# Decoder layer on one core: the cross-attention's projections as three one-pass products instead of one full-precision product

## The chip, the core and the metric

The kernel runs on one core of a Trainium2 chip. TensorE (PE) multiplies matrices, VectorE (DVE), ScalarE (ACT) and GpSimd (POOL) do the elementwise work, SyncE (SP) issues most DMAs; they run side by side and meet at semaphores. The metric is device time in microseconds (us) of one launch, as the median of several runs. Three runs of the kernel before took 409.7, 410.61 and 411.62 us, median 410.61.

## The reference

A pre-norm decoder layer over x of shape (8, 256, 256), all in float32:

```python
def reference(x, ctx, ...):
    x = x + retention(layernorm(x))          # q k^T * decay, times v; no softmax
    x = x + xattn(layernorm(x), ctx, ctx)    # the second attention: 16 heads of 16
    x = x + moe(layernorm(x))                # 16 experts, top-1, capacity 160
def xattn(query, key, value, wq, bq, wk, bk, wv, bv, wo, bo):
    q = query @ wq + bq;  k = key @ wk + bk;  v = value @ wv + bv
    scores = causal_mask(einsum('bqhd,bkhd->bhqk', q, k))
    attn = softmax(scores / 16)
    return einsum('bhqk,bkhd->bqhd', attn, v).reshape(B, S, D) @ wo + bo
```

## The kernel before

The eight batches are handled in four pairs of 512 tokens. There are three stretches. In the **retention** (`retention(p)` on each engine, p = 0 to 3) the rows of a pair are normalised (`apply1`), turned (`turn_rows`), split into a high and a low part (float32r, a format that TensorE takes in one pass) and multiplied in three products high*high, low*high, high*low (`PASSES`; `fold` and `values1`); `scores1` and `retain` finish the pair. A plain float32 product appears in the profile as two records per matmul, a one-pass product as one. DVE adds the result to x (`residual1`), takes the statistics for the second norm (`stats2`), POOL raises them to the power -1/2 (`norm2`), and DVE writes the normalised rows `xn2` (`apply2`). `retain(p-1)` comes on TensorE between `turn_rows(p)` and `fold(p)`.

The **second attention** needs q, k and v of a pair. Its projection is cut into ten pieces (`project(p, i)` on PE and ACT): pieces 0 and 1 turn `xn2`, 2 and 3 turn the context rows `cx`, 4 and 5 are q, 6 and 7 are k, 8 and 9 are v. Each fills one PSUM bank of 128x512 float32. ScalarE copies a turned piece out (L638) and writes the first bf16 part of q or k (L684); DVE forms the remainder (`rest`, L917, into `qk`), ScalarE rounds it to the second part (`middle`), DVE subtracts again (`split`, L924). DVE adds the value bias to v on its way into `va` (L935). Then SP copies the parts with 24 DMAs per pair into the stacked operands `qst` and `kst` (`stack_parts`, L380 and L385), and the first scores of the pair (`scores`, L1320) wait for all of them (`stack_in`).

Pair 0 is projected in one go at the end of `retention(2)` (`FIRST_PROJECTED`), with banks 2 and 3 in turn; the others are spread over numbered steps T. A batch has twelve steps; T = 0 to 23 hold the scores of batches 0 and 1 together with the pieces of pair 1 (at `PIECES` = 0, 2, 4, 6, 8, 10, 13, 15, 18, 20), T = 24 to 47 those of batches 2 and 3 with pair 2, T = 48 to 71 of batches 4 and 5 with pair 3. In each step DVE takes the maxima of one score bank (`maxima`, L946 and L950); three banks are in use, so TensorE may be three steps ahead. After twelve steps the maxima are turned (`maxima_turned`, L1339) and DVE writes them as `mrow` (`maxima_rows`, L958, L959), which SP copies (L391). The pairs 2 and 3 use one bank (7) for all their pieces, pair 1 two. Every engine's program is written out in order; no planner decides anything. The **experts** follow, and the change does not touch them.

## Time and profile before

| what | us |
|---|---|
| median of three runs | 410.61 |
| the profiled execution: its own time | 412.82 |
| its span | 411.1 |
| busy: PE, DVE, ACT, POOL | 373.1, 272.5, 179.1, 141.7 |
| the span ends with | experts from about 275 on |

The page also follows the chain of work that ended last: 61% of the span on it is TensorE's, 15% DVE's, 8% DMA, 6% SP's issuing, 3% POOL's. A row of a timeline or of the chain gives start, duration, engine, line and what is written from what, with a count; in a timeline the brackets give how long the engine had stood still before and what released it. The line L638 is a helper through which all of ScalarE's plain copies go.

### The profile page before, as it was taken

The page shows a single profiled execution, that of the slowest core. Times are in us where ns is not written, and L with a number is a line of the kernel's source. Part 1 is how long each engine was busy: PE and PEld are TensorE (multiplying, and loading weights), DVE is VectorE, ACT ScalarE, POOL GpSimd, SP SyncE. Part 2 cuts the span into 40 slices and gives each one's busy share as a digit, 9 for nine tenths or more (in the row PEclk, how much of TensorE's full clock was granted, in tenths as well). Part 3 has the DMA queues.
Part 4 walks back from the last instruction along what each step waited for, and adds up shares of the span by engine and source line. Part 5 has one row for each costly group of instructions (what it writes and reads, how often), then busy time and mean ns, then how long its engine had stood idle before and what let it go on. Part 6 is the DMA issues. An engine that isn't in the chain of part 4 may idle for free.

```text
span 411.1 us, 8803 instructions
## 1 busy us (share of the span) xinstructions
PE 373.1 (91%) x3362; PEld 308.5 (75%) x3362; DVE 272.5 (66%) x688; ACT 179.1 (44%) x355; POOL 141.7 (34%) x256
## 2 busy tenths in 40 slices
PE   8898999978799989998898887889899999999993
PEld 7787858745565667567676565789889989989991
DVE  3769866888557878678878525756557746665650
ACT  3221342234465638565655655134435334533430
POOL 4585503024233656435457452701110111011101
PEclk9999999999899999999999989999999999999998
DMA  7984057366410570047101006159999979887000
GB/s 227 352 220 113 4 160 195 73 245 178 128 51 3 159 204 31 27 125 227 44 28 53 30 23 231 64 174 383 370 343 325 310 246 316 294 296 234 27 11 6
DMA packets 61023, 67.10 MB, mean 163 GB/s; under 512 B 13237, under 2 KB 55799, under 8 KB 60981
## 3 DMA queue, kind: packets, MB, share of 16 engines
q1 hardware_dynamic: 58372, 62.19, 48.4%
q0 software_dynamic: 1728, 3.85, 2.7%
q8 instruction: 27, 0.44, 0.4%
q10 hardware_dynamic: 880, 0.50, 0.4%
q14 instruction: 16, 0.12, 0.1%
HBM read 43.04 MB, written 9.51 MB: 128 GB/s over the span
## 4 chain that ended last, share of the span: by engine, by line
PE 61%; DVE 15%; DMA 8%; SPq 6%; issue 4%; POOL 3%; ACT 2%; ACTq 0%; POOLq 0%; DVEq 0%
PE bank L1569 14%; PE bank L1296 6%; PE bank L1587 6%; DMA region_q<-slots 5%; PE bank L1382 4%; PE bank L1602 4%; PE bank L1591 3%; DVE mx L950 3%; PE bank L1440 2%; PE bank L1361 2%; PE bank L1302 2%; DMA bo_s<-in_L_xattn_bo_dram 2%; PE bank L1320 2%; DVE parts L924 2%; PE bank L1428 1%
## 5 line engine op out<-in xcount | busy, mean ns | idle before, releaser
L532 POOL TENSOR_SCALAR_AFFINE_SELECT pT<-pT 128x256 f32<-128x256 f32 (+1 forms) x96 | 46.4, 492 | 50.5 <-ACT pT L697 49.5
L697 ACT ACTIVATE pT<-bank 128x512 f32<-128x512 f32 x96 | 55.3, 597 | 18.2 <-PE bank L1361 9.9
L612 POOL DMA_INDIRECT out_dram<-region_q x20 | 19.5, 974 | 118.9 <-DVE region_q L1128 105.6
L791 ACT ACTIVATE hT_high<-bank 128x384 fp32r<-128x384 f32 (+1 forms) x48 | 21.9, 456 | 68.1 <-PE bank L1569 68.1
L950 DVE TENSOR_REDUCE mx<-bank 128x2 f32<-128x512 f32 x64 | 42.3, 682 | 1.5 <-PE bank L1327 1.2
L1150 DVE SCALAR_TENSOR_TENSOR hT_low<-bank,hT_high 128x384 fp32r<-128x384 f32 (+1 forms) x48 | 24.6, 512 | 27.8 <-ACT hT_high L791 27.7
L1569 PE MATMUL bank<-xdT,region_k 128*128 128x160 f32 x256 | 36.1, 299 | 0.0
L1569 PEld LDWEIGHTS bank<-xdT,region_k 128*128 128x128 f32 x256 | 35.1, 190 | 0.0
L1587 PE MATMUL bank<-w_high,hT_high 128*128 128x256 f32 x128 | 34.1, 293 | 0.0
L1587 PE MATMUL bank<-w_low,hT_high 128*128 128x256 f32 x128 | 32.7, 283 | 0.0
L638 ACT ACTIVATE oT<-bank 128x256 f32<-128x256 f32 (+1 forms) x41 | 17.1, 417 | 32.2 <-PE bank L1382 30.8
L1382 PE MATMUL bank<-pT,region_v 128*32 128x128 f32 (+1 forms) x512 | 28.4, 341 | 0.1
L946 DVE TENSOR_REDUCE mx<-bank 128x4 f32<-128x512 f32 x32 | 21.8, 680 | 7.8 <-PE bank L1320 7.8
L1361 PE MATMUL bank<-region_q,region_k 98*128 98x256 bf16 x128 | 24.9, 279 | 1.2 <-ACT pT L697 1.2
L1587 PEld LDWEIGHTS bank<-w_low,hT_high 128*128 128x128 f32 x128 | 24.5, 192 | 0.0
L1587 PEld LDWEIGHTS bank<-w_high,hT_high 128*128 128x128 f32 x128 | 24.4, 191 | 0.0
L1591 PE MATMUL bank<-w_high,hT_low 128*128 128x256 f32 x128 | 23.1, 283 | 0.0
L1382 PEld LDWEIGHTS bank<-pT,region_v 128*32 128x32 f32 x512 | 13.6, 111 | 12.0 <-issue 5.5
L1325 PE MATMUL bank<-region_k,region_q 96*128 96x128 bf16 x128 | 22.0, 223 | 0.1
L1327 PE MATMUL bank<-region_k,region_q 128*128 128x128 bf16 x128 | 21.9, 222 | 0.0
L568 POOL DMA_INDIRECT slots<-rec,slot_u x16 | 16.9, 1059 | 13.6 <-DMA region_q<-slots 8.0
L984 DVE TENSOR_TENSOR w_low<-region_k,w_high 128x1024 fp32r<-128x1024 f32 x12 | 14.2, 1221 | 8.1 <-ACT w_high L638 8.1
(211 smaller groups left out, 933.6 us busy)
## 6 DMA issues: line engine op xcount, KB each, us to landing
region_k<-in_L_ffn_w_dram SPq DMA_DIRECT2D x14, 1024.0 KB, 7.6
region_w<-in_L_ffn_w_dram SPq DMA_DIRECT2D x7, 1024.0 KB, 7.5
region_v<-in_L_ffn_w_dram SPq DMA_DIRECT2D x7, 1024.0 KB, 6.2
region_q<-parts SPq DMA_DIRECT2D x48, 128.0 KB
region_k<-parts SPq DMA_DIRECT2D x48, 128.0 KB
region_q<-in_L_ffn_w_dram SPq DMA_DIRECT2D x4, 1024.0 KB, 10.1
slots<-blank SPq DMA_DIRECT2D x1, 2600.0 KB, 15.3
region_q<-slots SPq DMA_DIRECT2D x20, 130.0 KB, 3.9
```

The lines of the kernel that those rows point to most:

```text
L532: pool.affine_select(out=view, in_=view, compare_op=ALU.is_ge, fill=0.0, base=0, pattern=[[0, heads], [1, P]], channel_multiplier=-1).then ...
L697: act.activation(pT[:, n % 6, :], bank[2 + n % 2], ACT.Exp, scale=1.0 / D ** 0.5).then_inc(exp_ok, 1)
L791: act.activation(hT_parts[0][:, f, :], hidden_rows[:, :, 0:P], ACT.Relu).then_inc(h_high_ok, 1)
L950: dve.tensor_reduce(mx[:, b % 2, 1, h:h + 2], SCORE_BANK[n % 3].rearrange("p (h k) -> p h k", h=2), AX, ALU.max).then_inc(s_max, 1)
L1150: dve.scalar_tensor_tensor(out=hT_parts[1][:, f, :], in0=hidden_rows[:, :, 0:P], scalar=0.0, in1=hT_parts[0][:, f, :].bitcast(F32), op0=AL ...
L1296: last = pe.matmul(piece_bank(p, i), (wq_p, wk_p)[which][:, k, g].rearrange("p d h -> p (d h)"), (xT, cT)[which][:, k, :], start=(k == 0), ...
L1325: pe.matmul(dst[:, i * S:i * S + P], qst[0:KS, p % 2, h, o + P:o + S], kst[0:KS, p % 2, h, o:o + P], start=True, stop=True)
L1361: last = pe.matmul(dst[:, i * S:(i + 1) * S], kst[0:KM, p % 2, h, o:o + P], qst[0:KM, p % 2, h, o:o + S], start=True, stop=True)
L1382: last = pe.matmul(dst, lhs, rhs, start=(kt_ == 0), stop=(kt_ == 1), skip_group_check=True)
L1569: last = pe.matmul(bank[1 + f // 3][:, (f % 3) * CAP:(f % 3 + 1) * CAP], w1_s[e % WR][:, k, f * P:(f + 1) * P], xdT[:, k, e % (2 * J), :], ...
L1587: pe.matmul(dst, hT_parts[0][:, f, :], w2_parts[part][:, e % 2, f, :], start=(f == 0 and part == 0), stop=False)
L1591: last = pe.matmul(dst, hT_parts[1][:, f, :], w2_parts[0][:, e % 2, f, :], start=False, stop=(f == FT - 1))
```

## The change

Three things change. (1) The projections of the second attention no longer multiply float32 once, but high and low parts in three one-pass products, as the retention does. The turned rows are written by ScalarE as high parts, and DVE subtracts them from the bank to get the low parts (`low_rows`, four per pair, each a 128x512 operation); `project` on PE waits for them (`rows_low`). The weights are split too: POOL's regrouping copies of wq and wk now give the high parts, and a new `weights_low` on POOL forms the other high part and all low parts in `retention(1)`, ahead of `norm2(0)`. The bias additions of `xs` (`bias_residual`) are shifted from p = 1 and 2 to p = 2 and 3. (2) The context rows are loaded into the buffer `qk`, so the load of the next pair's rows moves from piece 4 to the end of `stack_parts`. (3) The value bias is not added to v any more: since the weights of a softmax sum to one, bv @ wo is added to the output bias once. TensorE turns bv (`turn_values_bias`), multiplies it in `retention(1)` (`fold_values_bias`), DVE adds it to `bo_s`, and `retain(0)` waits for that (`bvo_ok`). v is now a plain copy of a whole bank, by ScalarE.

```diff
@@ POOL
+            def weights_low():
+                pool.tensor_copy(wv_parts[0], wv_s[:]).then_inc(perm_ok, 1)
+                for n, (which, k, g, of) in enumerate(by_heads):
+                    pool.wait_ge(perm_ok, n + 1)
+                    pool.tensor_tensor(wqk_parts[which][1][:, k, g], of,
+                                       wqk_parts[which][0][:, k, g].bitcast(F32), ALU.subtract).then_inc(w_low_ok, 1)
+                pool.wait_ge(perm_ok, 2 * KD * G + 1)
+                pool.tensor_tensor(wv_parts[1], wv_s[:], wv_parts[0].bitcast(F32), ALU.subtract).then_inc(w_low_ok, 1)
...
                 if p + 1 < PAIRS:
                     norm1(p + 1)
+                if p == 1:
+                    weights_low()
                 if p >= 1:
                     norm2(p - 1)
...
-                if 1 <= p <= 2:
-                    bias_residual(p - 1)
+                if 2 <= p <= 3:
+                    bias_residual(p - 2)
@@ ScalarE, project
+                    copy(va[:, p % 2, 2 * (i - 8):2 * (i - 8) + 2, :, 0:DH],
+                         piece_bank(p, i).rearrange("p (j h w) -> p j h w", j=2, h=H)).then_inc(pj_act, 1)
@@ DVE, retention
+                if p == 1:
+                    dve.wait_ge(bvo_pe, 1)
+                    dve.tensor_tensor(bo_s[:], bo_s[:], bank[2][:, D:2 * D], ALU.add).then_inc(bvo_ok, 1)
@@ DVE
-            def project(p, i):
-                if i >= 8:
...
+            def low_rows(p, i):
+                dve.wait_ge(pj_act, 10 * p + i + 1)
+                parts_T = (rows_T, ctx_T)[i // 2]
+                dve.tensor_tensor(parts_T[1][:, i % 2, :], piece_bank(p, i), parts_T[0][:, i % 2, :].bitcast(F32),
+                                  ALU.subtract).then_inc(rows_low, 1)
...
+                if piece_at(T - 1) and piece_at(T - 1)[1] < 4:
+                    low_rows(*piece_at(T - 1))
@@ SP
-                if i == 4 and p + 1 < PAIRS:
-                    sp.wait_ge(pj_pe, 10 * p + 4)
-                    sp.dma_start(cx[:], ctx_v[:, TPP * (p + 1):TPP * (p + 2), :]).then_inc(c_in[p + 1], 16)
...
+                if n == 2 * G - 1 and p + 1 < PAIRS:
+                    sp.dma_start(cx, ctx_v[:, TPP * (p + 1):TPP * (p + 2), :]).then_inc(c_in[p + 1], 16)
@@ PE
+            def fold_values_bias():
+                pe.wait_ge(bvT_ok, 1)
+                pe.wait_ge(gwT_ok, 1)
+                for k in range(KD):
+                    last = pe.matmul(bank[2][:, D:2 * D], oT2[:, 0, k, :], wo_s[:, k, :], start=(k == 0), stop=(k == KD - 1))
+                last.then_inc(bvo_pe, 1)
...
-                    pe.wait_ge(gwT_ok, 1)
+                    pe.wait_ge(bvo_ok, 1)
...
-                        last = pe.matmul(piece_bank(p, i), (wq_p, wk_p)[which][:, k, g].rearrange("p d h -> p (d h)"),
-                                         (xT, cT)[which][:, k, :], start=(k == 0), stop=(k == KD - 1))
+                        for a, b in PASSES:
+                            last = pe.matmul(piece_bank(p, i), wqk_parts[which][a][:, k, g].rearrange("p d h -> p (d h)"),
+                                             (rows_T, ctx_T)[which][b][:, k, :], start=(k == 0 and a == b),
+                                             stop=(k == KD - 1 and b == 1))
```

How this stands on the engines at three places. First POOL between `retention(0)` and `retention(2)`. Before, from the first `xT` of `retention(1)` on:

```order
L510 TENSOR_TENSOR xT<-xT_high,xT_low 128x512 x2
L475 TENSOR_SCALAR vare<-mv 128x4
L476 TENSOR_TENSOR rstd<-vare,mhalf 128x4
L475 TENSOR_SCALAR vare<-mv 128x4
L476 TENSOR_TENSOR rstd<-vare,mhalf 128x4
L496 TENSOR_TENSOR xs<-xs,bo_s 128x256 x4
L510 TENSOR_TENSOR xT<-xT_high,xT_low 128x512 x2
```

And now the same place:

```order
L477 TENSOR_SCALAR vare<-mv 128x4
L478 TENSOR_TENSOR rstd<-vare,mhalf 128x4
L513 CAST wv_high<-region_w 128x512
L516 TENSOR_TENSOR wq_low<-region_w,wq_high 128x128 x4
L516 TENSOR_TENSOR wk_low<-region_w,wk_high 128x128 x4
L519 TENSOR_TENSOR wv_low<-region_w,wv_high 128x512
L477 TENSOR_SCALAR vare<-mv 128x4
L478 TENSOR_TENSOR rstd<-vare,mhalf 128x4
L525 TENSOR_TENSOR xT<-xT_high,xT_low 128x512 x2
```

Ten operations stand between the first `rstd` (norm1 of pair 2) and the second (norm2 of pair 0), and the four bias additions behind it are gone from here.

Second, TensorE from the last product of `scores1(0)` to the first of `fold(1)`. Before:

```order
L1187 MATMUL bank<-cst,gw_c 128x16 x2
L1194 MATMUL bank<-cst,region_q 128x128 x8
L1256 MATMUL bank<-region_q 128x256 x2
L1258 MATMUL bank<-region_q 128x256
...
L1212 MATMUL bank<-xT_high,gram_high 128x512
```

Now, where L1213 turns bv, L1220 is bv @ wo and L1289 and L1291 are `retain(0)`:

```order
L1213 MATMUL bank<-cst,bv_s 128x128 x2
L1227 MATMUL bank<-cst,region_q 128x128 x8
L1220 MATMUL bank<-wo_s,oT 128x256 x2
L1289 MATMUL bank<-region_q 128x256 x2
L1291 MATMUL bank<-region_q 128x256
...
L1245 MATMUL bank<-xT_high,gram_high 128x512
```

Four small matmuls are new, and `retain(0)` now stands behind a product whose result DVE has to add first.

Third, DVE in the first steps T of the attention, from the residual of pair 3 to the first `mrow`. Before:

```order
L861 TENSOR_TENSOR xs<-xs,bank 128x256 x4
L950 TENSOR_REDUCE mx<-bank 128x2
L946 TENSOR_REDUCE mx<-bank 128x4
L950 TENSOR_REDUCE mx<-bank 128x2 x2
L946 TENSOR_REDUCE mx<-bank 128x4
L950 TENSOR_REDUCE mx<-bank 128x2
L835 BN_STATS stats<-xs 128x6 x4
L839 BN_AGGR mv<-stats 128x2 x4
L950 TENSOR_REDUCE mx<-bank 128x2
```

Now:

```order
L884 TENSOR_TENSOR xs<-xs,bank 128x256 x4
L956 TENSOR_TENSOR rows_low<-bank,rows_high 128x512
L969 TENSOR_REDUCE mx<-bank 128x2
L965 TENSOR_REDUCE mx<-bank 128x4
L956 TENSOR_TENSOR rows_low<-bank,rows_high 128x512
L969 TENSOR_REDUCE mx<-bank 128x2 x2
L956 TENSOR_TENSOR ctx_low<-bank,ctx_high 128x512
L965 TENSOR_REDUCE mx<-bank 128x4
L969 TENSOR_REDUCE mx<-bank 128x2
L858 BN_STATS stats<-xs 128x6 x4
L862 BN_AGGR mv<-stats 128x2 x4
L956 TENSOR_TENSOR ctx_low<-bank,ctx_high 128x512
```

Four subtractions of 128x512 stand between the maxima, each in the step behind its piece.

## Rows read from the trace of the kernel before

**Rows 1.** The chain of waits: start us, us, what, with its count.
```profile
37.92 1.21 DVE xT_low L888 x2
...
50.14 7.31 PE bank L1296 x16
57.45 3.62 PE bank L1302 x16
...
64.80 2.76 PE bank L1212 x12
67.56 2.87 PE bank L1222 x24
...
119.63 1.72 PE bank L1296 x4
```

**Rows 2.** Timeline of the retention; start us, us, engine, line, operation, count, idle before.
```profile
10.04 1.27 POOL L504 TENSOR_TENSOR wv_low<-region_w,wv_high 128x512 fp32r<-128x512 f32 x1 [2.08 <-ACT wv_high L638]
...
23.39 1.03 PE L1256 MATMUL bank<-region_q 128*128 128x256 f32 x4
...
25.80 0.59 PE L1212 MATMUL bank<-xT_high,gram_high 128*128 128x512 f32 x1
...
34.18 0.23 POOL L475 TENSOR_SCALAR vare<-mv 128x4 f32<-128x4 f32 x1 [3.31 <-DVE mv L839]
34.49 1.04 POOL L476 TENSOR_TENSOR rstd<-vare,mhalf 128x4 f32<-128x4 f32 x1
...
35.72 2.20 DVE L847 TENSOR_SCALAR xn<-xs,mv,rstd 128x256 f32<-128x256 f32 x4
...
36.27 2.92 POOL L496 TENSOR_TENSOR xs<-xs,bo_s 128x256 f32<-128x256 f32 x4 [0.73 <-DVE xn L847]
```

**Rows 3.** Timeline of the projection of pair 0.
```profile
48.57 2.20 DVE L847 TENSOR_SCALAR xn<-xs,mv,rstd 128x256 f32<-128x256 f32 x4
...
52.16 0.69 ACT L684 ACTIVATE parts<-bank,cols 128x512 bf16<-128x512 f32 x1 [1.59 <-PE bank L1296]
...
54.60 0.75 DVE L917 SCALAR_TENSOR_TENSOR qk<-bank,cols,parts 128x512 f32<-128x512 f32 x1 [0.96 <-ACT parts L684]
...
55.98 1.83 SPq L385 DMA_DIRECT2D region_q<-parts  x3
```

**Rows 4.** Timeline where SP's stacking ends and a pair's scores begin.
```profile
68.31 1.89 SPq L385 DMA_DIRECT2D region_k<-parts  x3
...
72.89 0.39 PE L1320 MATMUL bank<-region_k,region_q 128*128 128x128 bf16 x4
...
88.93 1.22 SPq L391 DMA_DIRECT2D region_q<-mrow  x2
...
106.11 1.91 SPq L385 DMA_DIRECT2D region_k<-parts  x3
...
109.82 0.40 PE L1320 MATMUL bank<-region_k,region_q 128*128 128x128 bf16 x4 [2.24 <-DMA region_k<-parts]
```

**Rows 5.** Busy time by stretch: PE, PEld, DVE, ACT, POOL; PE clock, DMA share, GB/s.
```profile
77.40:88.00 10.60, 9.06 (x89) 6.49 (x88) 9.90 (x22) 4.64 (x8) 1.27 (x2) 1.00 0.88 280
```

**Rows 6.** Timeline of steps T = 27 and 28, pair 2.
```profile
114.97 0.69 DVE L946 TENSOR_REDUCE mx<-bank 128x4 f32<-128x512 f32 x1 [2.02 <-PE bank L1320]
...
115.45 0.60 PE L1292 MATMUL bank<-cst,cx 128*128 128x128 f32 x4
```

**Rows 7.** Timeline of steps T = 38 to 48, pair 2.
```profile
133.65 0.60 SPq L342 DMA_DIRECT2D region_q<-zero_b  x1
...
145.38 1.99 PE L1302 MATMUL bank<-wv_s,cT 128*128 128x256 f32 x8 [1.14 <-DVE region_v L935]
...
149.65 1.90 SPq L385 DMA_DIRECT2D region_k<-parts  x3
...
153.38 0.38 PE L1320 MATMUL bank<-region_k,region_q 128*128 128x128 bf16 x4
```

**Rows 8.** Stretch of TensorE alone: us, busy, granted clock, DMA share, GB/s.
```profile
110.80:114.20 3.40, 3.40 (x25) 0.51 0.02 5
```

More of the change, by code:

```diff
@@ L95, in decoder_layer, with weight_parts @@
         ones_b = sb("ones_b", [P, P], BF16)
-        wq_s = sb("wq_s", [P, KD, D])
-        wk_s = sb("wk_s", [P, KD, D])
-        wv_s = sb("wv_s", [P, KD, D])
         wo_s = sb("wo_s", [P, KD, D])
-        wq_p = sb("wq_p", [P, KD, G, DH, HG])
-        wk_p = sb("wk_p", [P, KD, G, DH, HG])
+        def weight_parts(name, shape):
+            return tuple(stack.enter_context(nc.sbuf_tensor(f"{name}_{part}", shape, F32R))[:]
+                         for part in ("high", "low"))
+        wqk_parts = (weight_parts("wq", [P, KD, G, DH, HG]), weight_parts("wk", [P, KD, G, DH, HG]))
+        wv_parts = weight_parts("wv", [P, KD, D])
         gw_s = sb("gw_s", [E, D])
@@ L143, in decoder_layer @@
         pr = cut([2, 3 * P])
+        gw_c = cut([D], rows=E)
         again(0)
@@ L204, in at, with in_parts @@
                 return attention.enter_context(nc.sbuf_tensor(name, shape, dt))
-            xT = at("xT", [P, KD, PT])
-            cT = at("cT", [P, KD, PT])
+            def in_parts(name):
+                return tuple(attention.enter_context(nc.sbuf_tensor(f"{name}_{part}", [P, KD, PT], F32R))[:]
+                             for part in ("high", "low"))
+            rows_T, ctx_T = in_parts("rows"), in_parts("ctx")
             qk = at("qk", [P, G, PT])
@@ L516, in retention @@
                 if p == 0:
[L517 to L524 removed]
+                    pool.wait_ge(wb_in, 16 * 3)
+                    for which, k, g, of in by_heads:
+                        pool.tensor_copy(wqk_parts[which][0][:, k, g], of).then_inc(perm_ok, 1)
+                if 2 <= p <= 3:
+                    bias_residual(p - 2)
             def select(b, u, j):
@@ L1188, in turn_gates, with turn_values_bias @@
                 last.then_inc(gwT_pe, 1)
+            def turn_values_bias():
+                pe.wait_ge(wo_in, 16 * 3)
+                for k in range(KD):
+                    last = pe.transpose(bank[3][:, k * P:(k + 1) * P], bv_s[:, k * P:(k + 1) * P], ident)
+                last.then_inc(bvT_pe, 1)
+            def fold_values_bias():
+                pe.wait_ge(bvT_ok, 1)
+                pe.wait_ge(gwT_ok, 1)
+                for k in range(KD):
+                    last = pe.matmul(bank[2][:, D:2 * D], oT2[:, 0, k, :], wo_s[:, k, :], start=(k == 0), stop=(k == KD - 1))
+                last.then_inc(bvo_pe, 1)
             def turn_rows(p):
@@ L1301, in project @@
                         for k in range(KD):
-                            last = pe.matmul(piece_bank(p, i)[:, j * D:(j + 1) * D], cT[:, k, t * P:(t + 1) * P],
-                                             wv_s[:, k, :], start=(k == 0), stop=(k == KD - 1), skip_group_check=True)
+                            for a, b in PASSES:
+                                last = pe.matmul(piece_bank(p, i)[:, j * D:(j + 1) * D],
+                                                 ctx_T[a][:, k, t * P:(t + 1) * P], wv_parts[b][:, k, :],
+                                                 start=(k == 0 and a == b), stop=(k == KD - 1 and b == 1),
+                                                 skip_group_check=True)
                 last.then_inc(pj_pe, 1)
```

86 lines of the change are left out of this document (41 added, 45 removed).

## The prediction

> **What bounds the kernel now.** I read the page first for which engine the last chain of waits runs through, then the chain itself in order of time, then the timelines of the places where the chain leaves TensorE, and last the busy time by stretch. What matters is that the edited code lies in stretches with different limits. From the start to about 73 us there is the retention with the projection of pair 0 at its end, a hand-over between TensorE, ScalarE, DVE and POOL with little slack. From 77.4 to 88.0 us DVE is busy 9.90 of 10.60 us [rows 5]: TensorE waits for the maxima there. From 88.9 on SP issues DMAs without a pause until the last stack transfer is in and the scores of batch 2 start at 109.82, after TensorE stood 2.24 us [rows 4]. In pairs 2 and 3 TensorE and DVE set the pace for the first fourteen steps, and then SP's row of DMAs and TensorE arrive together [rows 7]. The experts, from about 275 us, are not touched and can only start later or earlier. So a shorter product is worth something only where TensorE ends last, and each new operation of DVE or POOL is to be priced where it stands.
>
> **What the products give.** Before, the four q and k pieces of pair 0 take 7.31 us together and the two v pieces 3.62; spread out, one q piece takes 1.72 [rows 1]. The retention shows the new kind: twelve one-pass products 128x512 take 2.76 us and twenty-four of 128x256 take 2.87 [rows 1]. A q or k piece is then six of the first, 1.38 us, a v piece twelve of the second, 1.44. Saved: 1.72 - 1.38 = 0.34 a q or k piece, 1.81 - 1.44 = 0.37 a v piece, so 2.1 us a pair and 8.4 in all, if all of it reached the end.
>
> **Retention.** *The value bias.* `retain(0)` ran from 23.39 to 25.80 us [rows 2] while ScalarE and DVE split the next pair's rows, so it hid their work. It now waits for bv @ wo (on TensorE ahead of it) and for DVE, which adds it only after its two subtractions for pair 1 (0.6 us each, 1.21 for two [rows 1]). I reckon the start of `retain(0)` at 25.75, and `fold(1)` 2.4 us later than before. That alone moves DVE's end of `retention(1)` by some 1.5 us, from 35.72 [rows 2] to 37.2, since DVE had stood still there before, waiting for the `norm1(2)` of a late POOL, and that wait takes up the rest.
> *The weights.* POOL stood idle for 3.31 us before `norm2(0)`, from 30.87 to 34.18 [rows 2]. `weights_low` now goes in there: a copy of 128x512, eight subtractions of 128x128 and one of 128x512. The last costs 1.27 like L504; four of 128x256 took 2.92, 0.73 each [rows 2], so on a line through both sizes 128x128 costs 0.46, and the copy is at most 1.27. The trace has neither kind in this shape. Bounds: from a quarter of 1.27 each and a free ride of the copy (8 x 0.32 + 1.27 = 3.8) to 0.73 each (8 x 0.73 + 2 x 1.27 = 8.4); I take 8 x 0.46 + 0.9 + 1.27 = 5.8. The `norm1(2)` ahead of it ends about 1.3 later, at 32.2. `norm2(0)` takes 1.35 (34.18 to 35.53 [rows 2]), so its result comes at 32.2 + 5.8 + 1.35 = 39.3. DVE's `apply2(0)`, ready at 37.2, waits until 39.3, and queued behind it on DVE are the subtractions of pair 2, for which `fold(2)` waits. DVE was already the last there: it went from `apply2` at 35.72 through L888, which ends at 37.92 + 1.21 = 39.13 [rows 1, 2], to `fold(2)`. So `fold(2)` moves by 39.3 - 35.7 = **3.6 us** (at the bounds 1.6 and 6.2). The bias additions that leave p = 1 don't help: POOL did them after the rstd. In p = 3 they fall into idle time.
> The Trainium skill, "GPSIMD Engine Reference", section Specifications, says that GpSimd shares its SBUF interfaces with VectorE and meets contention from DVE instructions with two SBUF inputs or in a two-port mode; the group of four above, 0.73 each, stood beside DVE's own `xn` work, so no clean price of the same operation is there to compare, and the rule would push `weights_low` towards its upper bound, and the sum with it from 9.0 to 11.6.
>
> **Pair 0.** The low parts queue on DVE behind `apply2(1)`, which ends at 48.57 + 2.20 = 50.8 [rows 3] (all times on the scale of before). Pieces 2 and 3 use the banks of 0 and 1 and must wait for their subtractions: 51.4, then 0.5 for the turning, 0.6 for ScalarE's copy, 0.6 for DVE. Piece 4 starts at about 53.3, where before it started at 50.14 [rows 1]. From there on two banks alternate, and each needs 1.38 (product) + 0.69 (ScalarE) + 0.75 (rest) [rows 3] and handing over, 2.9 for two pieces or 1.46 a piece against 1.83 before, so the late start of 3.2 is only partly made up: q, k and v end near 62.4 instead of 61.07. SP is worse off. Its unbroken row of DMAs starts with the first split part at 55.98 [rows 3], now about 58.3, and takes to 68.31 + 1.89 = 70.2 [rows 4], now 72.5; the last lands 1.8 us later (106.11 + 1.91 = 108.02 against 109.82 [rows 4]), at 74.3. The scores started at 72.8 [rows 4] and now at 74.5: **1.7 us** (bounds 1.0, where only TensorE's 1.3 counts and some is made up, and 2.5). The context rows of pair 1 are issued right behind and are wanted some 6 us later; I cost that load at nothing, hidden behind the end of the retention.
>
> **Pair 1.** DVE has 0.7 us of idle time in 10.6 [rows 5] and gets four subtractions of 0.6, in the first one a wait for ScalarE of 0.3: **2.7 us** until `mrow`, from which SP's chain starts (88.93 [rows 4]). Bounds 1.7 (all idle time used) and 3.1. Behind it SP has 27 DMAs to issue whatever TensorE does, so the shorter products and the v copies that DVE loses give nothing back.
>
> **Pairs 2 and 3.** In T = 24 to 38 three q and k pieces save 3 x 0.34 = 1.0. But all pieces use one bank, and a low part is done only after the maxima of the step behind its piece. Take piece 2: TensorE turned it at 115.45, DVE's maxima for T = 27 ran 114.97 to 115.66 [rows 6], and the subtraction needs 0.6 more, so piece 2 comes 0.9 later; pieces 1 and 4 come 0.3 later by the same count. 1.5 - 1.0 = 0.5 us lost in pair 2 and the same in pair 3: **1.0 us** (bounds -2.0, no wait at all, and +3.0, where DVE's 2.4 a pair all show). In T = 38 to 48 the v copies and products save TensorE about 2.2, a wait of 1.14 for DVE among it [rows 7]. SP, however, issues from 133.65 to 149.65 + 1.90 = 151.55 without a pause, its last transfer lands 1.8 later at 153.35, and the scores started at 153.38 [rows 7]: TensorE would only wait for it. I take 0.
>
> **The sum.** 3.6 + 1.7 + 2.7 + 1.0 = 9.0 us slower. Against the profiled execution's 412.8 that is 421.8; the median of the runs shown, 410.6, lies 2.2 below that execution, so I forecast a median of 419.6 us. The ends of the terms add up to +2.3 and +14.8.
>
> **Rivals.** *Small costs (B).* The same mechanism with the low prices: POOL's products cheap or quick enough to be ready with DVE (1.6), pair 0 by TensorE alone (1.0), DVE's idle time used (1.7), nothing lost or won later: +4.3, 414.9. For it: two of my terms are a few tenths from being hidden. Against: the waits stand in the written order.
> *The clock falls (C).* In my account TensorE stands still for 3 us ahead of `fold(2)` and for most of 48.6 to 53.3 in pair 0. After the wait of 2.24 us at 109.82 the granted clock was 0.51 for 3.40 us [rows 8], that is 1.2 instead of 2.4 GHz, which costs half of it, 1.7 us. One such fall gives 421.3, two 423.0. Against it: one fall does not tell what the next gap brings, and short products run in the second one. The Trainium skill, "TensorE: Matmul & The Clock Gate", section HAM oscillation, says that waits for data between bursts let TensorE fall back to half its clock, each time anew; by that rule both new gaps would be paid, and rows 8 agree for the one gap they show.
> *Faster (D).* If SP's transfers of pairs 2 and 3 are not what ends at T = 48 and 72, the savings pass: 2 x 2.2 there and 2 x 1.0 ahead of it, 6.4 gained, and with retention at 1.6, pair 0 at 1.0 and DVE's copies of pair 1 in gaps the sum turns to some -3.0, 407.6. The point from which it decides is whether the last stack transfer lands over 1 us ahead of TensorE; at 153.35 against 153.38 it does not, and SP has as many DMAs to issue as before.
> *No difference (E).* Half of D against B, 410 to 412.
>
> **Chances.** Forecast 0.48 (416.5 to 422.5), B 0.22, C 0.13, D 0.08, E 0.09. Half a per cent, 2.1 us, is about what a measurement of this kernel can tell from no change. Slower: the forecast, C and most of B, 0.80; same: E and the foot of B, 0.11; faster: D and a tail of E, 0.09. The range 412.5 to 424.5 leaves out D, most of E and the upper end of the sum.
>
> **What would show it.** `wv_high` to the second rstd on POOL should take 7 us and be followed by `xn2` on DVE, with an idle time of about 2 us released by POOL; L1220's sum should release `retain(0)`; TensorE should reach pair 0's first q product 7 to 8 us later than 50.14; the first `mrow` should come at 97 instead of 88.5; from 110 on the distance between the first scores of pairs 1, 2 and 3 should be as before within 1 us. It is wrong if `apply2(0)` does not wait for POOL, if DVE finds gaps for the low parts, or if the scores at T = 48 and 72 come sooner than 43 us after those before them.

## The result, and the profile after

The changed kernel takes 430.8 us (median of four runs, 428.7 to 431.7) against 410.15 (409.6 to 411.6): 1.048 times the time before, 95% interval 1.044 to 1.052. The forecast was 419.6 (412.5 to 424.5): the sign is right, the size is not; 20.7 us were lost where I had worked out 9. In the profiled executions the spans are 430.0 and 411.1; before's execution lay 2.7 above its median, after's 0.9, and this is why the traces show 18.9 of the 20.7. An execution now and then takes over 1.5% longer than the fastest of its kernel; this happened in e5, e8 and e9, and their times below are medians of the others.

The same landmarks in the two traces, with the forecast's terms beside them:

| landmark | before | after | lost in the stretch | forecast |
|---|---|---|---|---|
| `fold(2)` starts | 39.17 | 42.01 | 2.8 | 3.6 |
| first scores, T = 0 | 72.89 | 81.58 | 5.9 | 1.7 |
| T = 24 | 109.82 | 121.93 | 3.4 | 2.7 |
| T = 48 | 153.38 | 167.22 | 1.7 | 0.5 |
| T = 72 | 197.15 | 216.44 | 5.5 | 0.5 |
| end of the span | 411.1 | 430.0 | -0.4 | 0 |

**Retention.** The timeline of POOL, DVE and TensorE, to be held against [rows 2] (columns as there; L516 and L519 are `weights_low`, L870 is `apply2`, L1245 `fold`):

```profile
32.20 0.61 POOL L513 CAST wv_high<-region_w 128x512 fp32r<-128x512 f32 x1
32.77 2.13 POOL L516 TENSOR_TENSOR wq_low<-region_w,wq_high 128x128 fp32r<-128x128 f32 x4
36.75 1.27 POOL L519 TENSOR_TENSOR wv_low<-region_w,wv_high 128x512 fp32r<-128x512 f32 x1
38.30 1.04 POOL L478 TENSOR_TENSOR rstd<-vare,mhalf 128x4 f32<-128x4 f32 x1
39.38 1.38 DVE L870 TENSOR_SCALAR xn<-xs,mv,rstd 128x256 f32<-128x256 f32 x4 [1.34 <-POOL rstd L478]
...
42.01 0.50 PE L1245 MATMUL bank<-xT_high,gram_high 128*128 128x512 f32 x1 [1.05 <-DVE xT_low L911]
```

This is the picture that was forecast: `weights_low` from 32.2 to 38.0, 5.8 us, and DVE waiting for the rstd behind it. Two things are not. The four xn take 1.38 us, not the 2.20 of [rows 2], where POOL's bias additions followed them. And beside the first half of `weights_low` DVE's other normalisation (`apply1`) takes 2.36 us where before it took 1.38, at a place where DVE then waits for POOL in any case:

```profile
32.16 2.36 DVE L852 TENSOR_SCALAR region_q<-xs,mv,rstd 128x256 f32<-128x256 f32 x4 [0.59 <-POOL rstd L478]
```

**Pair 0.** The same view at its projection, to be held against [rows 3]:

```profile
51.30 2.91 POOL L499 TENSOR_TENSOR xs<-xs,bo_s 128x256 f32<-128x256 f32 x4
51.42 2.95 DVE L870 TENSOR_SCALAR xn<-xs,mv,rstd 128x256 f32<-128x256 f32 x4
54.28 1.28 DVE L956 TENSOR_TENSOR rows_low<-bank,rows_high 128x512 fp32r<-128x512 f32 x2
55.07 1.73 PE L1324 MATMUL bank<-cst,qk 128*128 128x128 f32 x8 [3.67 <-issue]
57.36 0.77 PE L1329 MATMUL bank<-rows_high,wq_high 128*128 128x512 f32 x1 [0.57 <-issue]
57.93 0.63 PE L1329 MATMUL bank<-rows_high,wq_low 128*128 128x512 f32 x1
58.36 0.63 PE L1329 MATMUL bank<-rows_low,wq_high 128*128 128x512 f32 x1
...
62.67 0.39 PE L1329 MATMUL bank<-ctx_high,wk_low 128*128 128x512 f32 x1
62.90 0.40 PE L1329 MATMUL bank<-ctx_low,wk_high 128*128 128x512 f32 x1
```

Three things to see. The same four xn now take 2.95 us, beside four additions of POOL that start with them; before, at this place, the first of them waited for the first xn:

```profile
49.12 2.91 POOL L496 TENSOR_TENSOR xs<-xs,bo_s 128x256 f32<-128x256 f32 x4 [0.74 <-DVE xn L847]
```

TensorE stands still for 3.67 us before the context rows. And its products then start 0.43 us apart, where from 62.4 on they start 0.23 apart: the clock is at 1.2 GHz instead of 2.4. The busy times by stretch (columns as in [rows 5]) say the same, and again 120 us later:

```profile
48.00:61.00 13.00, 8.76 (x41) 7.05 (x40) 8.88 (x21) 2.97 (x5) 4.18 (x6) 0.78 0.00 0
174.00:186.00 12.00, 9.66 (x79) 7.60 (x83) 7.75 (x21) 5.34 (x13) 5.34 (x12) 0.72 0.04 14
```

**Pair 3.** The timeline there, T = 50 to 55, the greatest surprise:

```profile
170.79 0.60 ACT L652 ACTIVATE rows_high<-bank 128x512 fp32r<-128x512 f32 x1 [0.37 <-PE bank L1324]
...
172.99 0.19 DVE L1035 COPY logits<-bank 128x32 f32<-128x32 f32 x1 [0.39 <-PE bank L1491]
...
174.49 0.15 DVE L1055 SCALAR_TENSOR_TENSOR gsm<-top,rec 128x2 f32<-128x2 f32 x1
174.56 0.68 DVE L956 TENSOR_TENSOR rows_low<-bank,rows_high 128x512 fp32r<-128x512 f32 x1
...
175.34 1.09 PE L1324 MATMUL bank<-cst,qk 128*128 128x128 f32 x4 [1.93 <-issue]
```

The high part of piece 1 is there at 171.39. DVE subtracts at 174.56: first it does the routing visit of batch 1 (L1035 to L1055), which itself waits for TensorE. Only then may TensorE turn piece 2, after 1.93 us of standing still, and it does so at 1.2 GHz: the four transposes take 1.09 us, in e1 below 0.63. Before, TensorE turned the same piece 5.3 us after the first scores of the pair, with no idle time ahead of it; now it is 8.1 us:

```profile
158.71 0.60 PE L1292 MATMUL bank<-cst,cx 128*128 128x128 f32 x4
```

Pieces 2 and 3 meet the next visits in the same way.

### The profile page after: what moved, and what is told of

It is laid out like the page before. It is cut to its first block, busy times and chain, and to the rows that moved or that the text cites. A ratio compares the mean times of both kernels' runs of the same rounds, so it can differ in the third digit from the quotient of the medians.

```text
span 430.0 us, 8985 instructions
## 1 busy us (share of the span) xinstructions
PE 375.9 (87%) x3432; PEld 320.6 (75%) x3432; DVE 278.9 (65%) x689; ACT 184.8 (43%) x364; POOL 146.9 (34%) x266
## 4 chain that ended last, share of the span: by engine, by line
PE 64%; DVE 12%; issue 6%; DMA 6%; SPq 4%; POOL 3%; ACT 3%; ACTq 0%; POOLq 0%; DVEq 0%
PE bank L1609 15%; PE bank L1627 7%; PE bank L1329 5%; PE bank L1419 4%; PE bank L1642 3%; PE bank L1631 3%; DMA region_q<-slots 2%; SPq L383 2%; PE bank L1477 2%; DVE mx L969 2%; PE bank L1324 2%; PE bank L1398 2%; PE bank L1357 2%; SPq L388 2%; PE bank L1394 2%
## 5 line engine op out<-in xcount | busy, mean ns | idle before, releaser
L1609 PE MATMUL bank<-xdT,region_k 128*128 128x160 f32 x256 | 36.1, 299 | 0.0
L1609 PEld LDWEIGHTS bank<-xdT,region_k 128*128 128x128 f32 x256 | 35.1, 190 | 0.0
L1364 PE MATMUL bank<-region_k,region_q 128*128 128x128 bf16 x128 | 22.7, 228 | 0.0
L1357 PE MATMUL bank<-region_k,region_q 128*128 128x128 bf16 x128 | 13.5, 232 | 9.4 <-DMA region_k<-parts 6.7
```

Of the source, the lines that this page charges most:

```text
L1357: last = pe.matmul(dst[:, i * P:(i + 1) * P], qst[:, p % 2, h, o:o + P], kst[:, p % 2, h, o:o + P], start=True, stop=True)
L1364: last = pe.matmul(dst[:, i * S + P:(i + 1) * S], qst[:, p % 2, h, o + P:o + S], kst[:, p % 2, h, o + P:o + S], start=True, stop=True)
L1609: last = pe.matmul(bank[1 + f // 3][:, (f % 3) * CAP:(f % 3 + 1) * CAP], w1_s[e % WR][:, k, f * P:(f + 1) * P], xdT[:, k, e % (2 * J), :], ...
```

## The experiments

Times are medians; each run's own kernel before lay at 410.0 to 410.9, and after at 430.8. Where a kernel's landmarks are given, they are read as in the table above.

### The order of DVE's low parts in the steps: e1

```diff
                     b, k = scored_at(T)
                     maxima(b, k // 3, k % 3)
+                if piece_at(T - 1) and piece_at(T - 1)[1] < 4:
+                    low_rows(*piece_at(T - 1))
...
                 for b, v in visits_at(T, DVE_VISITS, counts=COUNTS):
...
-                if piece_at(T - 1) and piece_at(T - 1)[1] < 4:
-                    low_rows(*piece_at(T - 1))
```

> The changed kernel with one move: in the steps of pairs 1 to 3 DVE does the subtraction for a piece's low part right behind the maxima of its step, ahead of the output visits, instead of behind them. Theory Q (the low parts queue behind visits): in the trace after, the low part of pair 3's piece 1 was ready to be done at 171.39, when ScalarE's copy ended, but DVE did it at 174.56 behind the routing visit, and TensorE stood still for 1.93 us before turning piece 2, again for 1.00 before the first q product, and ran at 1.2 GHz in between. Then the distance between the first scores of T = 48 and T = 72, 49.2 us after against 43.9 before, falls back to 44 to 45, the low part of piece 1 stands within 1 us of its copy, and the time is 4 to 5 us below 430.8: about 426. Theory W (my forecast's: each low part costs 0.3 to 0.9 wherever it stands, and the rest of the loss is the clock after waits for DMAs): within 1 us of 430.8, since the DMA waits ahead of T = 24 and T = 48 stay.

425.4 us (ratio to before 1.035, interval 1.030 to 1.041): 5.4 less. The stretch from T = 48 to 72 fell from 49.2 to 44.9; that of pair 2 stayed (45.2 against 45.3), and that of pair 1 grew from 40.4 to 41.5. Its timeline, same place:

```profile
171.12 0.60 ACT L652 ACTIVATE rows_high<-bank 128x512 fp32r<-128x512 f32 x1 [0.18 <-PE bank L1324]
...
172.84 0.68 DVE L956 TENSOR_TENSOR rows_low<-bank,rows_high 128x512 fp32r<-128x512 f32 x1
173.44 0.18 DVE L1035 COPY logits<-bank 128x32 f32<-128x32 f32 x1
...
173.63 0.63 PE L1324 MATMUL bank<-cst,qk 128*128 128x128 f32 x4
```

The subtraction stands ahead of the visit, TensorE turns the next piece when it ends, at full speed. Theory Q holds for pair 3, W falls.

### The weights' low parts: e2

```diff
-                if p == 1:
-                    weights_low()
                 if p >= 1:
                     norm2(p - 1)
+                if p == 1:
+                    weights_low()
```

> The changed kernel with POOL's subtractions for the weights' low parts (from the cast of wv to the last product) moved behind norm2(0) instead of ahead of it. Theory N (my forecast's retention term: apply2(0) waits for the second rstd behind those products): in the trace after, fold(2) starts at 42.01 instead of 39.17, 2.84 us later, and DVE's xn stands still 1.34 us for that rstd. Then fold(2) starts at 39.2 to 40.7 (the wait of retain(0) for the bias sum stays), and the time is 1.3 to 2.8 us below 430.8, 428.0 to 429.5. Theory R (the loss sits in retain(0), which waits for the bias sum and holds fold(1)): fold(2) stays at 41.5 or later, and the time is within 0.5 us of 430.8.

431.6, nothing gained, though `fold(2)` started at 40.84, 1.2 sooner. This is not the whole price of `weights_low`, for POOL now ran it beside the four xn, which took 2.21 us instead of 1.38:

```profile
37.38 2.21 DVE L870 TENSOR_SCALAR xn<-xs,mv,rstd 128x256 f32<-128x256 f32 x4
```

e8 and e12 below have the bias sum and no `weights_low`, and their `fold(2)` started at 39.70 and 39.47, 0.5 and 0.3 later than before. So of the 2.8 us some 2.3 were `weights_low`. Where the 1.2 of e2 went:

```profile
43.08 2.54 POOL L525 TENSOR_TENSOR xT<-xT_high,xT_low 128x512 f32<-128x512 f32 x2
...
45.89 1.04 POOL L478 TENSOR_TENSOR rstd<-vare,mhalf 128x4 f32<-128x4 f32 x1
46.96 1.38 DVE L852 TENSOR_SCALAR region_q<-xs,mv,rstd 128x256 f32<-128x256 f32 x4 [2.28 <-POOL rstd L478]
...
55.42 1.94 PE L1324 MATMUL bank<-cst,qk 128*128 128x128 f32 x8 [5.18 <-issue]
```

`weights_low` now ended at 43.1 and held up `norm1(3)` in POOL's queue; DVE waited 2.28 us for it and was no sooner at `apply2(1)`. TensorE, which was early, stood still for longer and turned the context rows at 55.42 (55.07 after). My expectation followed the gain only to `fold(2)`; neither of its theories named this.

### Leaving the low parts out: e4

The diff takes `low_rows` and the waits for `rows_low` out, and the products read the high part in place of the low one, so the low parts of the rows and of ctx are left out of the computation.

> The changed kernel without the sixteen subtractions that make the low parts of rows and ctx and without the waits for them; the three products read the high part in place of the low one, as many and as long as before. So the low parts of rows and ctx are left out of the computation. My forecast's terms for them: 1.7 in pair 0, 2.7 in pair 1 and 1.5 in each of pairs 2 and 3, 7.4 in all: 423.4. Theory Q+C (they make TensorE stand still, behind DVE's queue, and the clock falls in each gap): in pair 0 3 to 4 (scores(0) at 78 instead of 81.6), in pair 1 2.5 to 3.5, in pairs 2 and 3 together 7 (45.3 and 49.2 us between first scores, before 43.6 and 43.9): 12.5 to 14.5, so about 417. A theory in which SP's row of DMAs sets the end whatever DVE does would give only pair 0's and pair 1's part, 424 to 425.

413.0 (1.006, 1.003 to 1.009). The low parts cost 17.8 of the 20.7 us, more than any of the theories said. `fold(2)` started at 42.78, as late as in after, yet the scores at 75.37; the stretches were 37.4, 43.1 and 42.3 us (before 36.9, 43.6, 43.8). So without them the retention's loss stays and is nearly made up by shorter products. SP's row of DMAs did not set a floor at 43.6 in pairs 2 and 3, as I had thought (e16 below has 42.2 in pair 2).

### Shorter products: e5

```diff
-                        for a, b in PASSES:
...
+                        last = pe.matmul(piece_bank(p, i),
+                                         wqk_parts[which][0][:, k, g].rearrange("p d h -> p (d h)").bitcast(F32),
+                                         (rows_T, ctx_T)[which][0][:, k, :].bitcast(F32), start=(k == 0),
...
```

> The changed kernel with the products as before the change: one fp32 product of the high parts for each three one-pass ones; the low parts are still made and waited for, but not read (so their share is left out of the computation). It measures what the shorter products give in their new surroundings. By TensorE's busy time they save 0.34 a q or k piece and 0.37 a v piece, 8.4 us in all. Theory T (TensorE's time counts in pair 0 and in half of pairs 1 to 3): 433 to 436. Theory S (SP's and DVE's rows set the times of the scores, and the shorter products only lengthen TensorE's waits): within 1.5 us of 430.8. A third way, that the longer products cost all of the 8.4, gives 439.

434.3 (1.056, 1.051 to 1.061), theory T: of the 8.4 us that the products are shorter, some 3.5 reach the end. The profiled execution took 441.2, so no landmarks are read from it.

### The gap and the clock in pair 0: e3, e14, e6, e7

e3: `stay_warm(60, 0)` in `project(0, 2)`, ahead of its wait for the context rows:

> The changed kernel with 60 more warm products (128x128, bf16, result not used, into bank 0) on TensorE ahead of the turning of pair 0's context rows, where it stood still for 3.67 us. They take about 3.4 us at full clock and so leave the order and the waits as they are. Theory C (the clock): the granted clock, 0.78 of 48 to 61 us and 0.93 of 61 to 70, stays at 1.00; the nine one-pass products that ran 0.43 us apart instead of 0.23 take 1.8 us less, the turning 0.7 less; scores(0) start 2 to 2.5 us sooner than 81.6 and the time is 1.5 to 2.5 us below 430.8, about 428.8. Theory D (DVE and SP set the pace, the clock only fills time in which TensorE would have waited): scores(0) start within 0.7 us of 81.6 and the time stays within 0.7 us of 430.8.

437.3, slower by 6.5: the 60 products stood behind the wait for the low part (`rows_low`), which comes earlier in `project`. They ran from 55.62 to 61.71, in 6.09 us where they were to take 3.4, at a granted clock of 0.50 from 55 to 61 us. The first q product came 6.25 us later than in after, the scores of batch 0 only 3.8. The gap stood ahead of them as before, so this tells the clock from the wait only indirectly. e14 puts them ahead of every wait of `project(0, 2)`:

> The changed kernel with the 60 warm products of e3 ahead of TensorE's wait for pair 0's low parts, in the gap of 3.67 us, instead of behind it; at 2.4 GHz they take 3.4 us. Theory C (the fall of the clock in the gap costs pair 0 2.5 us, as e3's comparison gave: its first q product came 6.25 us later and its scores only 3.8): the granted clock stays at 1.00 through 48 to 61 us, the turning of the context rows still starts at 55.1, the scores of batch 0 at 79 to 79.5 instead of 81.6, and the time is 2 to 2.5 us below 430.8, 428.5. Theory D (pair 1 on DVE takes up what pair 0 gains): scores as said, but mrow within 0.5 us of 99.9, and the time within 0.7 us of 430.8.

Its timeline and stretch:

```profile
51.24 3.51 PE L1191 MATMUL bank<-ones_b 128*128 128x128 bf16 x60
...
55.05 1.27 PE L1326 MATMUL bank<-cst,qk 128*128 128x128 f32 x8 [0.30 <-issue]
...
57.44 0.39 PE L1331 MATMUL bank<-rows_high,wq_low 128*128 128x512 f32 x1
57.67 0.40 PE L1331 MATMUL bank<-rows_low,wq_high 128*128 128x512 f32 x1
...
48.00:61.00 13.00, 11.50 (x106) 9.84 (x105) 9.63 (x23) 3.77 (x7) 4.19 (x6) 1.00 0.02 4
```

The context rows are turned at the same moment (55.05), the clock stays at 1.00, the products are 0.23 apart, and the scores of batch 0 start at 78.59: 3.0 us of pair 0's 5.9 are the clock. The lead was still 3.3 at T = 72. But the median is 431.7. In the profiled execution the lead is 2.4 us at the first expert. The rows of the second then took longer to come (TensorE waited 1.65 us for DVE's copy of them, 0.51 in after), and TensorE began it at half clock: in the chain of waits the 32 products of L1609 take, in after, 4.58 us and, in e14 (L1611), 6.26:

```profile
295.72 4.58 PE bank L1609 x32
```

```profile
294.44 6.26 PE bank L1611 x32
```

Theory C is right for pair 0 and wrong for the time; that another fall eats the gain is seen in this one execution, not shown for all four.

e6 moves the four `low_rows` of pair 0 ahead of `apply2(1)` in DVE's `retention(2)`:

> The changed kernel with one move in pair 0: DVE does the four subtractions for the low parts of rows and ctx ahead of apply2(1), whose four xn took 2.95 us from 51.42, instead of behind it. Theory C (TensorE's gap of 3.67 us ahead of the context rows and the clock that falls in it are the price of pair 0): the two rows_low start at 51.5 to 52, the turning of the context rows at about 53.0 instead of 55.07, the first q product at 55 or sooner instead of 57.36, and most of the nine products at half clock run at full; scores(0) start at 77 to 78.5 instead of 81.6 and the time is 3 to 4.5 us below 430.8, 426 to 428. Theory S (the gap only matters by its own length, 2 us, as my forecast had it, with no clock term): about 429. Theory M (pair 1 on DVE is the bound, and what pair 0 gains is lost there): scores(0) come sooner, but the first mrow stays at 99 to 100 and the time within 1 us of 430.8.

426.9. The context rows were turned at 52.76, the first q product came at 54.84, the clock stayed at 1.00, the scores of batch 0 started at 76.29. Theory C by the time; that the clock is a part of it apart from the shorter gap (1.02 us) is shown by e14, not by this run. In pair 1 a part was given back: its stretch was 40.1 us, as in after (40.4).

e7 moves POOL's bias additions:

```diff
-                if 2 <= p <= 3:
-                    bias_residual(p - 2)
+                if p == 3:
+                    bias_residual(0)
+                    bias_residual(1)
```

> The changed kernel with one move on POOL: the output bias is added to pair 0's rows in retention(3) and no longer in retention(2), where these four additions (2.91 us from 51.30) ran beside DVE's four xn of 128x256. Those xn took 2.95 us there, 2.20 where POOL ran them in step behind DVE's, as before, and 1.38 us where POOL stood still (39.38). Theory P (POOL's two-input additions slow DVE's xn down): the four xn take 1.38 to 1.5 us, TensorE's context rows start at 53.5 instead of 55.07, and the time is 1.2 to 2.5 us below 430.8. Theory I (xn takes what it takes; the difference comes of the mix of instructions): the four stay above 2.2 us and the time within 0.7 us of 430.8.

427.5, 3.3 less, more than expected. The timeline's row of DVE's xn:

```profile
52.33 1.37 DVE L871 TENSOR_SCALAR xn<-xs,mv,rstd 128x256 f32<-128x256 f32 x4
```

The four xn take 1.37 us without POOL beside them and 2.95 with it. That makes TensorE's gap shorter by the same (2.08 instead of 3.67) and the fall of the clock too (0.87 in 48 to 61). The Trainium skill, "GPSIMD Engine Reference", section Specifications, says that GpSimd shares its SBUF interfaces with VectorE and meets contention with DVE instructions that have two SBUF inputs or run in a two-port mode. The trace agrees that the two engines disturb each other, and shows that here it was mostly DVE that paid: POOL's four additions took 2.91 and 2.92 us in both orders [rows 2], 0.73 each, and away from xn, in e7, 0.69 each (5.51 for eight). Of which of the two kinds xn is, no run here shows.

### The value part alone, and the additions alone: e8, e12, e11

e8 is the kernel before with part (3) of the change alone, the shift of the bias additions to p = 2 and 3 included:

> The kernel before with one part of the change alone: the value bias folded into the output bias (its loads, the product with wo and the wait of retain(0) included), v copied by ScalarE; products, rows, ctx buffer and weights as before. Theory A (retention pays): fold(2) starts 1.2 to 1.7 us later than 39.17, as in e2 (40.84), nothing comes back later as SP's DMAs set the scores of pairs 2 and 3: 411 to 412.5. Theory D (DVE's sixteen additions of v, with 1.14 us of TensorE's waiting in pair 2 and the same in pair 3, were on the path): 2 to 4 us below the kernel before, 406 to 408.

413.1 (1.005, 1.002 to 1.009). With e7's move and the sum for the output bias ahead of DVE's two subtractions, e12:

> e8_values_only (414.0, value bias folded and v by ScalarE, fp32 products as before) with the bias additions of pair 0 in retention(3) and the sum for the output bias ahead of DVE's two subtractions. Theory P: 1.5 to 2.5 us below e8, 411.5 to 412.5, about the kernel before. Theory D (with the retention mended, DVE's relief shows): 408 to 410. Theory A (nothing gained, e8's loss lies elsewhere): 413.5 to 414.5.

413.9 (1.009, 1.006 to 1.012). The value part gains nothing and costs 2 to 4 us; in e12's profiled execution `fold(2)` started at 39.47, the scores of T = 0, 24, 48 and 72 at 73.12, 109.82, 154.37 and 198.06, so the only visible loss beyond 0.2 is 1.0 in pair 2. The rest I can't place. e7's move in the kernel before, e11:

> The kernel before with one move: the output bias is added to the rows of pairs 0 and 1 by POOL in retention(3), no longer in retention(1) and (2), where it runs beside DVE's xn (four of 128x256 took 2.20 us there). Theory P (POOL's additions slow DVE down, e7 showed 1.37 in place of 2.95): the four xn take 1.4 us, fold(2) starts 0.8 us sooner than 39.17, and the time is 0.5 to 1.5 us below the kernel before. Theory I (the four additions only move, and DVE's time there is covered): within 0.4 us of it.

410.1 (0.999, 0.997 to 1.001): no difference. The four xn took 1.37 and 1.38 us, `fold(2)` started at 38.23 and the scores of batch 0 at 72.04, 0.85 sooner; at T = 72 the lead was 1.1 and by the end of the span 1.0 (410.1 against 411.1), which the medians don't show. The same contention costs 3 us where it lies ahead of a gap (there it is also the larger: 2.95 against 2.20 us) and nothing that can be measured where it does not.

### All reordered: e9, e10, e15

e9 joins e1, e6 and e7, calls `weights_low` in `retention(2)` between `norm1(3)` and `norm2(1)`, and puts the bias sum ahead of DVE's subtractions:

> The changed kernel with the same work in another order, five moves together: low parts ahead of the visits in the steps (e1, -5.4), low parts of pair 0 ahead of apply2(1) (e6, -4.0), pair 0's bias additions on POOL in retention(3) (e7, -3.3), the weights' low parts on POOL in retention(2) between norm1(3) and norm2(1), and in retention(1) DVE's sum for the output bias ahead of its two subtractions. Theory Q+C+P (most of the loss is waiting in queues that the order makes, and the clock that falls in it): e6 and e7 overlap in pair 0, together about -5; the retention gives back 2 of the 3 us it lost; 5.4 + 5 + 2 = 12.4 below 430.8, 418.4 (416.5 to 420.5), fold(2) at 40 or sooner. Theory O (the effects overlap, since DVE's work in pair 1 and SP's rows take up what comes early): 422 to 425.

420.9 (1.024, 1.020 to 1.029): 9.9 us back, between the two theories. `fold(2)` started at 39.30, the scores at 75.38, 114.44, 158.51 and 203.90: pair 3's stretch is 45.4 instead of 49.2, pair 1's 39.1 instead of 40.4.

e10 is e9 with 60 warm products ahead of the wait for pair 1's stack (`WARM_STACK`, 14 in e9):

> e9_reordered with 60 in place of 14 warm products ahead of the wait for pair 1's stack, where TensorE stands still for 4 us after the 14 and comes back at a granted clock of 0.50 for 4 us. At full clock 60 last 3.4 us, within the wait. Theory C: the clock stays at 2.4 GHz, the scores of batch 2 start as early, and the steps behind them take 1.5 to 2.5 us less: 416 to 417. Theory X (what the chip grants does not hang on such products, or the steps are set by DVE): within 0.7 us of e9_reordered.

421.5 (1.028, 1.024 to 1.032): the granted clock was 1.00 in 114 to 118 us (0.63 in e9), and no time was gained. The pair 2 stretch was 1.2 us shorter (42.9), but the last stack transfers were in at 115.9 instead of 114.4, as SP took 3.04 us to issue the last three where in e9 it took 1.91. What made it slower is not shown. Theory X by the time, C by the clock.

In e9 TensorE waited 1.83 us for POOL's last weights before it turned the first rows. e15 puts this wait ahead of the first product:

> e10_reordered_warm with TensorE's wait for the weights' low parts moved from ahead of pair 0's first turning to ahead of its first product. In e9 TensorE stood still for 1.83 us there, released at 49.68 by POOL's last subtraction, before it turned the rows at 49.74. Theory W: the turning starts at 47.9 to 48, DVE's low parts come next as soon as it has ended its retention work, the scores of batch 0 start 1 to 1.8 us sooner than 75.5, and the time is 1 to 1.8 us below 421.5: 420. Theory V (the product waits for POOL at nearly the same time): within 0.5 us of 421.5.

421.9, nothing. The turning did start at 47.76, but the low parts on DVE came only at 49.66, behind its retention work; the q product at 52.53 was 1.4 sooner than in e9 and e10 (53.94) and the scores of batch 0 0.6 sooner than in e10. At T = 24 the lead over e10 was 1.3, but the gap behind the 60 warm products was now 2.90 us instead of 1.93, the granted clock in 114 to 118 us was 0.63 instead of 1.00, and at T = 48 the lead was 0.3. So those products keep the clock in one of the two runs only.

### The low parts on other engines: e13, e16

In both, which start from e10, ScalarE copies each turned piece of pairs 1 to 3 a second time and POOL subtracts:

```diff
+    copy(whole[:, i % 2, :], piece_bank(p, i)).then_inc(rows_whole, 1)
...
+    pool.tensor_tensor(parts_T[1][:, i % 2, :], whole[:, i % 2, :], parts_T[0][:, i % 2, :].bitcast(F32), ALU.subtract)
```

> e10_reordered_warm with another way to the low parts of pairs 1 to 3: ScalarE copies each turned piece a second time, whole, into a buffer of its own (0.60 us), and POOL subtracts the high part from that there (1.27 us like its other two-input 128x512 operation); DVE does none, and TensorE's bank is free after ScalarE's second copy. The load of expert 0's second weights waits until this buffer is no longer used. Theory Q (what is left of the low parts' cost is their place in DVE's queue, and TensorE's wait for it): the stretches between the first scores of T = 0, 24, 48 and 72, 39.1, 44.1 and 45.4 us in e9, fall towards 37.4, 43.1 and 42.3 of e4_no_low; with 0.6 us a pair for ScalarE's second copy, 4 us less than e9/e10: about 417. Theory L (any low part costs its latency, whoever makes it, since TensorE's products need it): within 1 us of 421.5. Theory K (POOL's additional operations slow DVE down, as e7 showed for xn, and ScalarE's exponentials come late): over 422.5.

424.3, worse than e10 by 2.8. The waits of TensorE from 75 to 210 us (total, times, longest):

```profile
PE bank L1345 <- POOL rows_low L548: 6.6, 1, 6.6
```

One wait of 6.6 us: POOL's first low part stood behind `norm2(3)`, which waits for statistics that DVE takes in step 7. The stretches of pairs 2 and 3 were shorter than in e10 (42.5 and 44.3 against 42.9 and 46.5). So it was again a place in a queue. With `norm2(3)` in step 8 and e15's wait:

> e13_pool_low with the wait of e15 moved too, and with POOL's norm2(3) in step 8 of the score loop, no longer ahead of it: in e13 POOL's first low part of pair 1 was queued behind norm2(3), which waits for the statistics that DVE makes in step 7, and TensorE waited 6.6 us for it. Theory Q (the place in the queue is the price, not the low part): that wait goes, the stretch of pair 1 falls from 44.5 us in e13 to 37.5 to 38.5 (36.9 before, 37.4 in e4_no_low, 39.1 in e9), those of pairs 2 and 3 stay at 42.5 and 44.3, and the time is 6 to 8 us below e13's 424.3: 416.5 to 418.5, and below e15 by 2 to 3. Theory L (a low part that two engines make one after the other costs its latency): the stretch stays above 40, and the time above 420.

416.15 (1.011, 1.005 to 1.017), 5.7 below e15 on the same chip. The stretches were 37.9, 42.2 and 44.5 us; the wait was gone. Theory Q: the low part costs less where nothing stands ahead of it. How much of the 5.7 is the place in the queue and how much DVE's time, which is now free of twelve subtractions, these runs don't separate. This is the best order found. It needs 14.7 us less than the changed kernel, and is still 5.6 slower than the kernel before.

## Why the prediction missed

The median lies above even the upper ends of its terms, which add up to 14.8 us, or 425.4. Two terms of the sum failed, pair 0 and pairs 2 and 3.

- **Retention, 3.6 forecast, 2.8 at `fold(2)`.** Mechanism and price of `weights_low` (5.8 us) were right, and `apply2(0)` started at 39.38, where 39.3 was forecast. The 0.8 too much is in one sentence, that the bias additions which leave p = 1 don't help: they had made the xn slow, 2.20 us, and without them it takes 1.38. The same saving is why the bias sum alone costs so little: it moves `apply2(0)` from 35.72 to 37.04 in e8, and 0.8 comes back. The 128x128 subtractions took 0.53 and 0.49 us each (0.46 forecast); DVE beside them did not raise this price towards its upper bound of 0.73; it was DVE's own time that rose (2.36 above). That a shift of `weights_low` alone would help was wrong in my reading too: POOL's queue passes the delay on.
- **Pair 0, 1.7 forecast, 5.9.** This term failed. (a) I took `apply2(1)` at 2.20 us from [rows 3]; but I had noted that the bias additions were moved without asking what they now run beside. In [rows 2], and in the row of before under Pair 0, they wait for the first xn and lag; in after their rows are long ready, all four run beside DVE, and xn takes 2.95. e7 gives 3.3 for this, part of it through (b). (b) The fall of the clock was only a rival, with a chance of 0.13 and a price of 1.7 a fall. e14 gives 3.0 at the scores of batch 0, in its profiled execution. In the sum it belonged beside the gap that I had worked out myself. The Trainium skill, "TensorE: Matmul & The Clock Gate", section HAM oscillation, was cited there for waits that let the clock fall each time anew; the stretches at 0.78 and 0.72, after gaps of 3.67 and 1.93 us, agree that a new wait was paid anew both times.
- **Pair 1, 2.7 forecast, 3.4.** The first `mrow` was issued at 99.88, 2.3 later than the late start alone (88.93 plus 8.7), against 2.7; behind it SP had two groups of three DMAs that took 3.51 and 3.07 us where before one took 3.20.
- **Pairs 2 and 3, 1.0 forecast, 7.2.** This term failed most, in one step: "a low part is done only after the maxima of the step behind its piece". I took T = 27 for the pattern, where no visit stands between. In pair 3 visits of the earlier batches stand there, and the subtraction came 3.2 us after ScalarE's copy. e1 moves only the subtractions and gives 5.4 us, some 4.4 of it in this stretch. In pair 2, where 0.5 was forecast and 1.7 measured, e1 changes nothing; without the low parts the stretch is 43.1 (e4), but which wait makes the 1.7 is open. The tie of SP's row with TensorE [rows 7] did not hide it: what was late was the row's start, since q and k came late (SP's `zero_rows` 29.6 us after the first scores of T = 48, before 24.3).
- **Shorter products, 8.4 by TensorE's time.** Some 3.5 of them arrive (e5), which is what the terms held for them (1.5 of the late start of 3.2 in pair 0, 1.0 each in pairs 2 and 3).
- **The value copies and the buffer of the context rows** cost nothing by the forecast. The load was hidden in all traces; the value part alone costs 2 to 4 us (e8, e12), and the delay of `fold(2)` explains 0.3 to 0.5 of it. Open.
- **Of what should show:** the first q product at 7 to 8 us later than 50.14 (it was 57.36, 7.2), `wv_high` to the second rstd (7.1 us), and the bias sum that releases `retain(0)` (after 1.04 us) were as said; DVE's wait for the rstd was there, but 1.34 us and not about 2. The `mrow` at 97 was 99.9, and the distances from T = 24 to 48 and from 48 to 72 were 45.3 and 49.2, 1.7 and 5.5 more than before, not within 1.

## What to carry to other kernels

When an operation is put on an engine, list what stands ahead of it in that engine's queue at each place where it occurs, not at one, and who waits for it: here four subtractions a pair, 0.68 us each, cost 17.8 us, and 5.4 of them come back by place alone, with one move. A wait that makes TensorE stand still is to be priced with the clock behind it. And an operation that is moved on POOL is to be priced by what DVE does beside it.

## What the runs showed of the hardware

- DVE's xn (128x256, float32, SBUF to SBUF) took 0.34 us each alone (1.37 for four), 0.55 with POOL's additions in step behind, 0.74 with them beside it; POOL's additions took 0.73 in both, and 0.69 away from xn (e7).
- POOL's subtraction of 128x128 took 0.53 us (2.13 for four), of 128x512 1.27, its cast of 128x512 0.61. Beside the cast and these subtractions DVE's four normalisations took 2.36 and 2.21 us instead of 1.38 (after, e2).
- 60 products of 128x128 in bf16 took 3.51 us ahead of the gap's end and 6.09 behind it (e14, e3): it matters on which side of the wait they stand. Behind it the granted clock was 0.50 from 55 to 61 us.
- The same 60 products ahead of the wait at T = 24 were followed by a granted clock of 1.00 in e10 (gap behind them 1.93 us) and 0.63 in e15 (2.90 us), both in 114 to 118 us.
